# A cross-attention loop whose keys are made half a stage ahead of its values

### Which function is being tuned?

```python
    def _L0_xattn_ref(x, context, Wq, Wk, Wv):
...
        q = x @ Wq.T
        k_raw = context @ Wk.T
        v_raw = context @ Wv.T
...
        q = _rmsnorm(q)
        k = _rmsnorm(k)
        scale = HEAD_DIM ** (-0.5)
        scores = jnp.einsum('bhnd,bhmd->bhnm', q, k) * scale
        attn = jax.nn.softmax(scores, axis=-1)
        out = jnp.einsum('bhnm,bhmd->bhnd', attn, v)
        return out.transpose(0, 2, 1, 3).reshape(b, n, NHEADS * HEAD_DIM)
...
    x = x + _L0_xattn_ref(_layernorm(x, axis=-1), ctx_2048, L0_xattn_Wq, L0_xattn_Wk, L0_xattn_Wv)
    x = x + _L0_attn_ref(_layernorm(x, axis=-1), L0_attn_Wqkv, L0_attn_Wproj)
    x = x + _L0_ffn_ref(_layernorm(x, axis=-1), L0_ffn_wq_gate, L0_ffn_s_gate, L0_ffn_wq_up, L0_ffn_s_up, L0_ffn_wq_down, L0_ffn_s_down)
    return x
```

### What was edited?

The projections of a chunk are now all made in the stage before it is used: the keys in steps 0 to 3 and the values in steps 4 to 7, in place of values of the next chunk and keys of the chunk after. With it move the key's high, square and low parts (ScalarE steps 2 and 4, VectorE steps 3 and 4), the sums of its squares (TensorE step 4, turned in step 5), the copies of the values (ScalarE step 6 and step 0 of the next stage) and the split of the context (two chunks ahead in place of three). The keys of chunk 1 are no longer made ahead of the loop. The exponentials have three buffers in place of two, and the products with values of two steps are done together in every second step. In the last stage scores are made for two heads at a time, and the products go step by step. The transposes and the residual of the first pass move from behind the loop into stage 60, and the first half of the layer norm's statistics into stage 61.

Buffers, the order of the banks, and ScalarE:

```diff
-        probs = [region(142 + 8 * b, 8).rearrange("p (j n) -> p j n", n=N) for b in range(2)]
+        probs = [region(142 + 8 * b, 8).rearrange("p (j n) -> p j n", n=N) for b in range(3)]
...
         SCORES, OUTS, WORK = 0, 4, 6
+        PROBS_AT = (0, 1, 2, 0, 1, 0, 2, 1)
...
-        VALUE0, SUMS, VALUE1, KEY0, KEY1 = range(5)
+        KEY0, KEY1, VALUE0, SUMS, VALUE1 = range(5)
...
 
+        TAIL = (STAGES - 1) * STEPS
+        BACK_STAGE = STAGES - 4
+
+        def tail_step(s, u):
+
+            return s * STEPS + u - TAIL if isinstance(s, int) and s * STEPS + u >= TAIL else None
+
+        def probs_of(s, u):
+
+            k = tail_step(s, u)
+            return probs[PROBS_AT[u] if k is None else -k % 3]
+
+        def back_bank(q, t):
+
+            return ps[:, OUTS + t % 2 if q == 0 else 2 + t, :]
...
-                return ps[:, task_bank((KEY0, KEY1)[half], b), :].rearrange("p (g m) -> p g m", m=CM)
+                return ps[:, task_bank((KEY0, KEY1)[half], 1 - b), :].rearrange("p (g m) -> p g m", m=CM)
...
-            value_copy(0, 0, 1)
-            ctx_high(2, 0)
-            key_high(1, 1, 0)
-            key_square(1, 1, 0)
...
             def stage(s, b, p):
                 for u in range(STEPS):
                     n = s * STEPS + u
-                    if u == 0 and there(s, 1):
-                        key_high(s + 1, 1 - b, 1)
+                    if u == 0:
+                        at_least(act, pv_done, s * GP - GP)
+                        value_copy(s, b, 1)
                     if u in (2, 4) and there(s, 1):
-                        at_least(act, pv_done, s * STEPS)
-                        value_copy(s + 1, 1 - b, u // 2 - 1)
-                    if u == 6 and there(s, 2):
-                        key_high(s + 2, b, 0)
+                        key_high(s + 1, 1 - b, u // 2 - 1)
+                    if u == 4 and there(s, 1):
+                        key_square(s + 1, 1 - b, 1)
+                    if u == 6 and there(s, 1):
+                        at_least(act, pv_done, s * GP)
+                        value_copy(s + 1, 1 - b, 0)
                     if u == 0:
                         act.wait_ge(key_rs_ready, s + 1)
                     g, t = group_of(u)
-                    act.wait_ge(scores_ready, n + 1)
-                    at_least(act, pv_done, n - 1)
-                    at_least(act, probs_summed, n - 1)
+                    k = tail_step(s, u)
+                    if k is None:
+                        act.wait_ge(scores_ready, n + 1)
+                        at_least(act, pv_done, s * GP + (u + 1) // 2 - 1)
+                        at_least(act, probs_summed, n - 1)
+                    else:
+                        if (n - 3) % MT == 0:
+                            act.wait_ge(pv_half, (n - 3 - (TAIL - MT)) // MT + 1)
+                        else:
+                            act.wait_ge(pv_done, (n - 3) // MT + 1)
+                        act.wait_ge(probs_summed, n - 2)
                     for j in range(QUAD):
                         head = QUAD * g + j
-                        nc.scalar.activation(probs[u % 2][:, j], ps[:, SCORES + j, :], ACT.Exp,
+                        if k is not None and j % 2 == 0:
+                            if j == 2 and u % 2 == 1 and (due := denominators_due(s, u - 1, p)):
+                                denominators_out(*due)
+                            act.wait_ge(scores_ready, TAIL + 2 * k + j // 2 + 1)
+                        nc.scalar.activation(probs_of(s, u)[:, j], ps[:, SCORES + j, :], ACT.Exp,
                                              scale=rs_key[b][:, t, head:head + 1]).then_inc(probs_ready, 1)
-                    if due := denominators_due(s, u, p):
+                    if k is None and (due := denominators_due(s, u, p)):
                         denominators_out(*due)
                     if isinstance(s, int) and s in (0, 1) and u in W_STEPS:
                         split_w(W_KV2 + s * 4 + W_STEPS.index(u))
                     if isinstance(s, int) and s in (NCH, NCH + 1) and u in W_STEPS:
                         split_w(W_SA + (s - NCH) * 4 + W_STEPS.index(u))
-                    if u == 0 and there(s, 1):
-                        key_square(s + 1, 1 - b, 1)
-                    if u == 6 and there(s, 2):
-                        key_square(s + 2, b, 0)
-                    if u in (4, 5) and there(s, 3):
-                        ctx_hi(s + 3, 1 - b, u - 4)
+                    if u == 2 and there(s, 1):
+                        key_square(s + 1, 1 - b, 0)
+                    if u in (4, 6) and there(s, 2):
+                        ctx_hi(s + 2, b, u // 2 - 2)
```

VectorE:

```diff
-        def self_attention_and_ffn_dve(dve, step, split_w, ln_tile, ln_low):
-            dve.wait_ge(x_again, 16)
-            dve.wait_ge(den_inverted, PASSES * GP)
-            for k in range(2 * TT):
-
-                q, t = divmod(k, TT)
-                dve.wait_ge(front_ready, FRONT_BACK + k + 1)
-                xs = x1[:, t, 512 * q:512 * q + 512]
-                bank = ps[:, (FRONT_BACK + k) % 4, :]
-                heads = bank.rearrange("p (h d) -> p h d", d=DH1)
-                step(nc.vector.tensor_tensor(heads, heads, rden[:, q, t, :].unsqueeze(2).to_broadcast([P, HP, DH1]), ALU.mult))
-                nc.vector.tensor_tensor(xs, bank, xs, ALU.add).then_inc(front_free, 1)
-                if (q, t) == (1, 0):
-                    dve.wait_ge(front_free, FRONT_BACK + TT + 1)
-                    ln_tile(0, 1, x1, norm_b, FRONT_LN2)
-            dve.wait_ge(front_free, FRONT_BACK + 2 * TT)
+        def self_attention_and_ffn_dve(dve, step, split_w, ln_tile, ln_low, residual):
+            residual(1, 0)
+            dve.wait_ge(back_free, TT + 1)
+            ln_tile(0, 1, x1, norm_b, FRONT_LN2)
+            residual(1, 1)
             ln_low(0, 1, xb_hl, FRONT_LN2)
+            dve.wait_ge(back_free, TT + 2)
             ln_tile(1, 1, x1, norm_b, FRONT_LN2)
+            residual(1, 2)
+            residual(1, 3)
+            dve.wait_ge(back_free, 2 * TT)
...
-                for k in range(2):
-                    step(nc.vector.bn_stats(bn[:, k, :], src[:, t, 512 * k:512 * k + 512]))
-                step(nc.vector.bn_aggr(mv[:, t, :], bn[:, :, :]))
+                for k in (1,) if ln == 1 else (0, 1):
+                    step(nc.vector.bn_stats(bn[:, t, k, :], src[:, t, 512 * k:512 * k + 512]))
+                if ln == 1:
+                    dve.wait_ge(back_stats, t + 1)
+                step(nc.vector.bn_aggr(mv[:, t, :], bn[:, t]))
...
-                at_least(dve, pv_done, count * MT + MT)
+                dve.wait_ge(pv_done, count + 1)
                 at_least(dve, outs_added, count)
                 if first:
                     ins = nc.vector.tensor_copy(att[:, p * GP + g], ps[:, bank, :])
                 else:
                     ins = nc.vector.tensor_tensor(att[:, p * GP + g], ps[:, bank, :], att[:, p * GP + g], ALU.add)
                 ins.then_inc(outs_added, 1)
+
+            def residual(q, t):
+
+                k = q * TT + t
+                if k == 0:
+                    dve.wait_ge(x_again, 16)
+                dve.wait_ge(den_inverted, (q + 1) * GP)
+                dve.wait_ge(back_ready, k + 1)
+                xs = x1[:, t, 512 * q:512 * q + 512]
+                bank = back_bank(q, t)
+                heads = bank.rearrange("p (h d) -> p h d", d=DH1)
+                nc.vector.tensor_tensor(heads, heads, rden[:, q, t, :].unsqueeze(2).to_broadcast([P, HP, DH1]),
+                                        ALU.mult).then_inc(back_scaled, 1)
+                dve.wait_ge(back_scaled, k + 1)
+                nc.vector.tensor_tensor(xs, bank, xs, ALU.add).then_inc(back_free, 1)
+
+            def first_stats(t):
+
+                dve.wait_ge(back_free, t + 1)
+                nc.vector.bn_stats(bn[:, t, 0, :], x1[:, t, 0:512]).then_inc(back_stats, 1)
...
                 for u in range(STEPS):
                     g, t = group_of(u)
                     n = s * STEPS + u
-                    if u >= 1 and (due := denominators_due(s, u - 1, p)):
+                    in_tail = tail_step(s, u) is not None
+                    due = denominators_due(s, u - 1, p) if u >= 1 else None
+                    if due and not in_tail:
                         invert(*due)
-                    if u % 2 == 0 and not (p == 0 and first and u == 0):
+                    if in_tail and u % 2 == 1:
+                        done = (u - 3) // 2
+                        add_outs(s * GP + done, p, done % GP, OUTS + done % 2, False)
+                        if due:
+                            invert(*due)
+                    if not in_tail and u % 2 == 0 and not (p == 0 and first and u == 0):
                         done = u // 2 - 1
                         add_outs(s * GP + done, p - 1 if first and u == 0 else p, done % GP, OUTS + done % 2,
                                  (first and u > 0) or (second and u == 0))
```

(229 more changed lines are left out.)

3 lines of the change are left out of this document (1 added, 2 removed).

### What did one profiled run look like?

How to read it: one execution, slowest core, us unless ns; L and a number is a source line. 1 busy time by engine, 2 the same in 40 slices (tenths; PEclk the granted TensorE clock), 3 DMA queues, 4 the chain that set the end, 5 groups by cost and what they waited for, 6 DMA issues and landing times. The chain is left out here.

```text
span 2929.5 us, 56646 instructions
## 1 busy us (share of the span) xinstructions
PE 2868.9 (98%) x22849; PEld 1344.7 (46%) x22849; DVE 2039.9 (70%) x2470; ACT 1834.4 (63%) x3012; POOL 27.9 (1%) x38
## 2 busy tenths in 40 slices
PE   8999999999999999999999999999999978998999
PEld 4544444444444444444444444444444424444444
DVE  7677777777777777777777777777777777366641
ACT  5676666666666666677666666666666663363640
POOL 0000000000000000000000000000000000000110
PEclk9999999999999999999999999999999999999999
DMA  4200000000000000121000000000000003202640
GB/s 181 94 30 29 29 29 29 29 29 29 29 29 29 29 29 30 44 66 66 29 29 29 29 29 29 29 29 29 29 29 29 30 1 108 87 1 75 228 143 30
DMA packets 29563, 139.19 MB, mean 48 GB/s; under 512 B 3488, under 2 KB 3488, under 8 KB 21280
## 3 DMA queue, kind: packets, MB, share of 16 engines
q1 hardware_dynamic: 29472, 137.92, 13.5%
HBM read 135.81 MB, written 2.10 MB: 47 GB/s over the span
## 5 line engine op out<-in xcount | busy, mean ns | idle before, releaser
L1257 PE MATMUL ps<-arena 128*128 128x256 f16 (+1 forms) x11072 | 1821.1, 320 | 8.1 <-DVE arena L1067 4.5
L997 ACT ACTIVATE arena<-ps,arena 128x512 f32<-128x512 f32 x2048 | 1239.4, 688 | 460.3 <-PE ps L1407 447.7
L1257 PEld LDWEIGHTS ps<-arena 128*128 128x128 f16 x11072 | 1044.0, 98 | 926.8 <-issue 347.8
L1226 DVE TENSOR_TENSOR arena<-arena 128x2048 f32<-128x2048 f32 x504 | 1154.3, 2290 | 301.1 <-ACT arena L997 301.1
L1311 PE MATMUL ps<-arena 128*32 128x512 f32 x4096 | 545.7, 605 | 2.3 <-DVE rden L1192 1.4
L1407 PE MATMUL ps<-arena 32*128 32x512 f16 x6144 | 422.9, 378 | 13.1 <-ACT arena L997 13.1
L1185 DVE TENSOR_TENSOR arena<-ps,arena 128x512 f32<-128x512 f32 x248 | 171.5, 691 | 196.1 <-PE ps L1311 196.1
L1407 PEld LDWEIGHTS ps<-arena 32*128 32x128 f16 x6144 | 113.1, 93 | 238.5 <-issue 158.5
L881 ACT ACTIVATE arena<-ps 128x512 f32<-128x512 f32 x128 | 76.4, 597 | 185.2 <-PE ps L1257 185.2
L1311 PEld LDWEIGHTS ps<-arena 128*32 128x32 f32 x4096 | 80.9, 108 | 219.8 <-issue 191.4
L1049 DVE SCALAR_TENSOR_TENSOR arena<-arena 128x1024 f16<-128x1024 f32 x128 | 155.5, 1217 | 7.2 <-ACT arena L875 7.2
(11 more groups left out here) (95 smaller groups left out, 837.8 us busy)
## 6 DMA issues: line engine op xcount, KB each, us to landing
arena<-in_ctx_t SPq DMA_DIRECT2D x64, 1024.0 KB, 4.8
arena<-in_wqkv_t SPq DMA_DIRECT2D x24, 512.0 KB, 4.2
arena<-in_wg_t SPq DMA_DIRECT2D x22, 512.0 KB, 3.5
arena<-in_wu_t SPq DMA_DIRECT2D x22, 512.0 KB, 4.7
arena<-in_wd_t SPq DMA_DIRECT2D x22, 512.0 KB, 4.8
arena<-in_wkv_t SPq DMA_DIRECT2D x16, 512.0 KB, 12.2
arena<-in_wq_t SPq DMA_DIRECT2D x8, 512.0 KB, 10.5
arena<-in_wproj_t SPq DMA_DIRECT2D x8, 512.0 KB, 3.4
```

What stands on the lines that cost most here:

```text
L997: nc.scalar.activation(probs[u % 2][:, j], ps[:, SCORES + j, :], ACT.Exp, scale=rs_key[b][:, t, head:head + 1]).then_inc(probs_ready, 1)
L1226: ins = nc.vector.tensor_tensor(acc, acc, p_flat, ALU.add)
L1257: return nc.tensor.matmul(dst, left[a](d), right[b_](d), start=(i == 0), stop=last_item)
```

### How fast was the old version?

| | |
|---|---|
| median of three runs | 2931.2 us |
| the profiled execution, its own time | 2931.32 us |
| its span in the trace | 2929.5 us |
| TensorE busy (PE) | 2868.9 us, 98% |
| VectorE busy (DVE) | 2039.9 us, 70% |
| ScalarE busy (ACT) | 1834.4 us, 63% |
| granted clock of TensorE, mean | 0.997 |
| projections and other split products, L1257 | 1821.1 us on PE |
| products with values, L1311 | 545.7 us on PE |
| scores, L1407 | 422.9 us on PE |
| exponentials, L997 | 1239.4 us on ACT |
| sums of the softmax, L1226 | 1154.3 us on DVE |

### What was expected?

TensorE was taken as the limit throughout the cross-attention loop. 2931 - 28 (pairs) + 107 (wait) - 15 (ends) + 6 (stage 60) = 3001 us; likeliest put at 2993 us, range 2965 to 3012 us.

### Faster or slower?

The kernel now needs 2.2% more time.

The changed kernel takes 2996.22 us (median of four runs, 2993.38 to 2999.0 us) against 2932.64 us of the kernel before: 1.0216 times as long, 95% interval 1.0198 to 1.0234. The change costs 63.6 us.

A forecast was written before the change was run, and what follows sets the result against it.

The forecast's parts named there:

- The wait: Step 4: TensorE's key sums wait for VectorE's add and low part, 1.7 us in each of 63 stages, 107 us.
- Pairs of products: Cross-attention loop: products with values run in pairs, four per stage, saving about 0.45 us a stage, 28 us over 63 stages.
- The ends: Around the loop's ends: keys filling stage 62 save 5 us, half steps in stage 63 4, shorter residual chain 6.
- new cost in stage 60: Transposes and waits of the residual, moved into stage 60, cost some 6 us.
- The term for that chain: End of the kernel: half of the residual leaves the chain where VectorE is busy 7.73 of 8 us, saving about 6 us.
- The way to the other side: Key sums find both halves ready, the low part getting through before the add; about 2894 us; faster had chance 0.07.

### Why was the prediction right in the main, and where its terms were off?

**The main cause.** The kernel became slower because TensorE, which sets the pace in every stage of the cross-attention loop, waits about 1.6 us in each of 63 stages for the low part of the next chunk's keys, before it can sum their squares. VectorE makes that low part behind an add that needs the products TensorE has only just made (1.17 us of the 1.58 us in a middle stage), and the rest of the wait, 0.41 us, is VectorE's softmax sum ahead of both. With nothing but the sums (and their turning and norms) moved one step later, the kernel took 2902.1 us in place of 2996.2 us; with the low part put ahead of the add on VectorE instead, it took 2922.1 us. From either side the wait is shown to be the cause, and without it, or with a quarter of it, the changed kernel is faster than the one before (2931.0 us in those runs).

**The wait.** The prediction let TensorE stand still at the key sums until VectorE has added the pair's result and made the low part: 1.7 us a stage, 107 us in all. The trace gives 1.58 us in a middle stage (2.0 us in four of the 63 stages, 0.7 us in one), 100.5 us in all. The step was sound, its size 7% high: VectorE starts the low part 0.61 us after the add's start, before the add's 0.69 us are over, and the signal to TensorE takes 0.05 us where 0.1 us was put.

**Pairs of products.** The prediction had the products with values of two steps, now done together, save 0.45 us a stage, 28 us. Two steps with a pair take 8.83 us against 8.96 us before, 0.13 us less, so four pairs give about 0.52 us a stage, 33 us; that is as forecast, a little larger. With nothing but the pairs put into the kernel before, it took 2911.7 us in place of 2931.0 us, and its stage was 0.41 us shorter. That is 0.11 us less than 0.52 us, because before the change the key sums stood right behind a product, 0.89 us from it in place of 1.00 us; in that kernel they follow scores, and this saving is lost. The Trainium skill, "TensorEngine Tiling (Array Packing)", section "Key Properties", states that changing the tiling mode drains TensorE. The rows agree as far as they go: the same eight-matmul product costs 1.00 us between scores and projections, which have other shapes, and 0.86 us as the second of a pair. The operands' type changes there with the shape (f16 and f32), and no run takes the two apart.

**A wait that the prediction had not seen.** In step 7 the step without products is too short for ScalarE: from its scores to the next are 3.56 us, where a step with the same work and no wait takes 3.45 us in the kernel before with only the pairs put in. In a middle stage the exponentials end at 2006.32 and the next scores start at 2006.45, 0.1 us after TensorE could have started them. In the 50 middle stages that are 37.60 and not 37.49 us long, that is 5.5 us. This is read from the trace; no run removes it. It made up for part of what the other terms were off by.

**The length of a stage in all four kernels** follows from these terms, from 36.42 us: after the change - 0.52 + 1.58 + 0.11 gives 37.59 us (measured 37.60). With the low part ahead of the add, the wait is 0.41 us and the sum 36.42 us (measured 36.44). With the sums a step later the large wait is gone, but 0.11 us is lost because the sums no longer stand behind a product: 36.12 us (measured 36.12). With pairs alone, 36.42 - 0.52 + 0.11 gives 36.01 us (measured 36.01).

**The ends.** Forecast were 15 us saved (5 us by keys made in stage 62 and not ahead of the loop, 4 us by scores for two heads at a time, 6 us by a shorter chain of residual and layer norm behind the loop) and 6 us of new cost in stage 60. The first scores start 8.8 us earlier. Stage 62, now with a full load of projections, costs 4.5 us more without the wait (31.9 us before, 2356.58 to 2388.49, against a full stage of 36.4 us). From the first scores of the last stage to the first projection behind the loop are 39.40 us in place of 51.95 us: 3.5 us of the 12.6 us by scores for two heads at a time, 9.1 us by the shorter chain of residual and layer norm behind the last product. Together that saves 16.9 us. The term for that chain was too small, 6 us in place of 9.1 us. These parts are read from the traces; no run has one of them alone. Moving the first pass's residual into stages 60 and 61 costs 5.9 us (40.39 and 40.73 us from sums to sums, in place of 37.60 us each).

**The sum** of the measured terms is - 32.8 + 100.5 + 5.5 + 5.9 - 16.9 = 62.2 us, and the spans differ by 62.1 us. The predicted time, 2993 us, was put 8 us under the prediction's own sum of 3001 us on the ground that the wait might be shorter; it was, by 6.5 us. That the time was met as closely as it was is in part luck: the pairs and the ends gave 7 us more than forecast, and the wait that nobody had seen took 5.5 us of that back.

**The way to the other side** that the prediction named, key parts ready in time and about 2894 us, did not happen; the kernel with the sums moved one step shows what it would have looked like, 2902.1 us, 8 us more. On the side of cost are the unseen wait in step 7 (5.5 us), the 0.11 us that the sums lose away from a product (7 us) and, in the profiled run, 4 us behind the loop (492.8 us from the first projection there to the end in place of 488.8 us), where the granted clock read 0.52 in one stretch of 8 us; against them stand the 7 us by which pairs and ends gave more than forecast.

### What carries over to other kernels?

Where one engine is busy 98% of the time, ask of every move which wait it puts behind the newest work of that engine. Here the sums came to stand right behind a product, and what they needed stood, on VectorE, behind the add of that same product: a wait of 1.58 us in a middle stage, against a gain of 0.52 us from the regrouping. An engine takes its instructions in order, so a piece that is ready early is late if it is written behind one that is not. The Trainium skill, "TensorE: Matmul & The Clock Gate", section "Architectural detail: the array is 16× 32×32, not 1× 128×128", states that VectorE and ScalarE are strict first-in first-out; the trace of the changed kernel agrees: the low part, whose inputs were ready at 2025.30, started only at 2027.46, behind the softmax sum that ended at 2026.37 and behind the add, for which VectorE stood idle for 0.48 us. The better repair here was to move the consumer by one step, which cost 0.11 us a stage, rather than to reorder the producer, where the next instruction in line (a softmax sum of 2.29 us) still held it long enough to leave 0.41 us of the wait.

### What did the runs show of the hardware?

The granted clock of TensorE fell in the last two stages when only the pairs were put into the kernel before; in the kernel before itself it did not, in the same stages. Both are bound there by ScalarE. Before, TensorE was idle for 1.53 us at a time, 3.75 to 5.4 of 8 us busy, and the clock stayed at 1.00, the level of 2.4 GHz. With pairs most of the idle time came in one piece of 2.53 us in every second step, with TensorE busy 3.5 to 6.3 of 8 us (the slower matmuls themselves count in that), and the clock read 0.79 and 0.57 in single stretches of 8 us, so partly at the level of 1.2 GHz. The work behind four of the six pieces of 2.53 us was slowed, a block of scores taking 1.35 to 1.47 us in place of 0.83 us; behind the other two it ran at full speed. The end of the loop lost 6.4 us; about 4.3 us of that lie in the three steps with slowed scores (an estimate from the starts of the blocks in both kernels: 0.9, 0.6 and 2.8 us).

With pairs, a slowed and an unslowed block; then the kernel before:

```profile
2355.55 1.35 PE L1408 MATMUL ps<-arena 32*128 32x512 f16 x12 [2.53 <-ACT arena L998]
...
2370.56 0.83 PE L1408 MATMUL ps<-arena 32*128 32x512 f16 x12 [2.53 <-ACT arena L998]
```

```profile
2378.43 0.83 PE L1407 MATMUL ps<-arena 32*128 32x512 f16 x12 [1.53 <-ACT arena L997]
```

The Trainium skill, "TensorE: Matmul & The Clock Gate", section "What's actually happening", states that the throttled clock is the default and that activity releases it. The trace agrees in so far as the slow stretches all begin behind an idle piece. Whether the length of a piece or the moment at which it fell was the reason, no run tells apart, and two pieces of the same length had no such effect. In the changed kernel the scores for two heads at a time keep TensorE 6.9 to 7.3 of 8 us busy in the last stage, and the clock there is 1.00.
